# A layer's token choice: its sums on TensorE, six rounds to a sequence from the first sequence on, and the stages around it rearranged

### What is the reference?

```python
# second layer, expert part: each of 8 experts takes TOK/8 tokens by its gate, y = W2(silu(W1 x) * (W3 x)), weighted and added up
# third layer, mixer: scores of a window of 16 positions, softmax, weighted sum
score[t, k] = sum(v * tanh(w2 x[t + k - 7] + w1 x[t]))
# third layer, expert part: 8 experts of equal size; each in turn takes the C best tokens that are left
for e in range(E):
    s = jnp.where(taken, -jnp.inf, scores[:, e])
    _, idx = jax.lax.top_k(s, C)
    parts.append(idx)
    taken = taken.at[idx].set(True)
```

### What does the change do?

The third layer's choice starts with the first sequence and takes six slots with each. TensorE sums the comparisons themselves, in 32 matmuls of BF16 for a round, in place of VectorE's reduction and one matmul. The addition of a chunk is cut into halves. In the tail the turned weights and the outputs use two banks each. The bound of the scores is found by TensorE, not GpSimd.

Beside that, the second layer's experts move two copies from VectorE to ScalarE, list tokens in another order and build their one-hot tile block by block; the third layer's two normalizations become one phase that takes the second one's scale from the first one's variance; and the zeros of the band in DRAM are written during the second layer's mixer.

```diff
 def gathered_experts(...):
...
                 for e in range(E + 1):
                     if e < E:
                         turn(e)
-                    if e + 2 < E:
-                        list_tokens(e + 2)
-                    if e < E:
                         up(e, 0)
                     if e >= 1:
                         down(e - 1)
                     if e < E:
                         up(e, 1)
+                    if e + 2 < E:
+                        list_tokens(e + 2)
...
+                    act.activation(xt[:, e % 2, :], pt[:, :, :].rearrange("p b t -> p (b t)"), ACT.Copy).then_inc(xt_saved, 1)
...
+                    for j in range(GB):
+                        ins = act.activation(y[:, e % 2, j, :], py[:, j, :], ACT.Copy, scale=weight[:, e, j:j + 1])
...
-                    dve.tensor_tensor(place[:, e % 2, :, :], r.lane[:, e, :].unsqueeze(2).to_broadcast(full),
-                                      r.column[:, :].unsqueeze(1).to_broadcast(full), ALU.is_equal).then_inc(built, 1)
+                    for b in range(BLK):
+                        ins = dve.tensor_scalar(place[:, e % 2, b, :], r.column[:, :], r.lane[:, e, b:b + 1], None, ALU.is_equal)
+                    ins.then_inc(built, 1)
...
                 build(0)
+                find(0)
                 build(1)
-                find(0)
                 find(1)
                 build(2)
...
+def norm_and_norm(...):  # GpSimd's part; the normalized tokens are saved, turned, scaled again and routed in one pipeline
+                for g in range(GRP):
+                    r, t, var = first[:, g, :], second[:, g, :], mv[:, g, :, 1]
+                    pool.wait_ge(stats_ready, g + 1)
+                    link(pool.tensor_scalar(r, var, LN_EPS, None, ALU.add))
+                    link(pool.tensor_tensor(r, r, c.minus_half[:, :], ALU.pow))
+                    pool.tensor_tensor(t, r, r, ALU.mult).then_inc(first_ready, 1)
+                    pool.wait_ge(first_ready, g + 1)
+                    link(pool.tensor_tensor(t, t, var, ALU.mult))
+                    link(pool.tensor_scalar(t, t, LN_EPS, None, ALU.add))
+                    pool.tensor_tensor(t, t, c.minus_half[:, :], ALU.pow).then_inc(second_ready, 1)
...
 def layer2_mix_and_choose(...):
-    LEAD = 2
+    SLOTS = (2, 1, 2, 1)
+    CHOSEN = -(-TURNS * PER // sum(SLOTS))
+    LATE = BATCH // 2
+    def slots_at(m, n):
+        first = sum(SLOTS) * m + sum(SLOTS[:n])
+        return [divmod(k, PER) for k in range(first, first + SLOTS[n]) if k < TURNS * PER]
...
+        def turned_in(b):
+            return (pt if b < LATE else ps[b % 2])[:, :]
+        def out_in(b):
+            return po[:, :] if b < LATE else pp[b % 2][:, 0, :]
...
-                        pe.matmul(p_count[:, 0:T], c.ones[:, :], part[:, :], start=True, stop=True).then_inc(count_ready, 1)
+                        for b in range(BLK):
+                            ins = pe.matmul(p_count[:, 0:T], ones16[:, :], reached[:, b, :], start=(b == 0), stop=(b == BLK - 1))
+                        ins.then_inc(count_ready, 1)
...
+                    for n in range(CHUNKS):
+                        turns = slots_at(m, n)
+                        for e, s in turns[0:1]:
+                            count_over(e, s)
+                        if n == 0 and m + 2 < BATCH:
+                            project(m + 2)
+                        if m < BATCH:
+                            if n == 0 and m >= 2:
+                                pe.wait_ge(score_saved, m - 1)
+                            measure(m, n)
+                        for e, s in turns[1:]:
+                            count_over(e, s)
...
-                        step(dve.tensor_tensor(reached[:, :, :], mine.unsqueeze(1).to_broadcast(wide), thr[:, :].unsqueeze(2).to_broadcast(wide),
-                                               ALU.is_ge))
-                        dve.tensor_reduce(part[:, :], reached[:, :, :], AX.X, ALU.add).then_inc(part_ready, 1)
+                        wide = [P, BLK, T]
+                        dve.tensor_tensor(reached[:, :, :], mine.unsqueeze(2).to_broadcast(wide), thr[:, :].unsqueeze(1).to_broadcast(wide),
+                                          ALU.is_ge).then_inc(part_ready, 1)
...
                     for n in range(CHUNKS):
+                        turns = slots_at(m, n)
+                        for half in range(2):
+                            mine = turns if len(turns) == 1 else turns[half:half + 1]
+                            if mine and (half == 0 or len(turns) == 2):
+                                count_front(*mine[0])
+                            if n == 0 and half == 0 and 0 <= m - 1 < BATCH:
+                                save_scores(m - 1)
+                            if m + 1 < BATCH:
+                                add(m + 1, n, half)
+                            if mine and (half == 1 or len(turns) == 2):
+                                count_back(*mine[0])
...
-                    if m == BATCH:
+                    if m == CHOSEN:
                         places()
```

More of the change, by code:

```diff
@@ L325, in _, with norm_and_norm, rows, statistics @@
                         n.save_ch(act, g - late)
+def norm_and_norm(nc, c, st, norm_tok, gain, shift, cent, score, fetch, fetched, ready, ffn, ffn_fetched, landed):
+    E = cent.shape[1]
+    with ExitStack() as ctx:
+        mem = Memory(nc, ctx)
+        gate = mem.sb("n2_gate", [P, 3, GB, D])
+        stats = mem.sb("n2_stats", [P, GRP, GB, 6])
+        mv = mem.sb("n2_mv", [P, GRP, GB, 2])
+        first = mem.sb("n2_first", [P, GRP, GB])
+        second = mem.sb("n2_second", [P, GRP, GB])
+        bias = mem.sb("n2_bias", [P, GRP, GB])
+        again_ch = mem.sb("n2_again_ch", [P, 2, GB, P])
+        pt = [mem.psum(f"n2_pt{n}", [P, GB, P]) for n in range(2)]
+        pa = [mem.psum(f"n2_pa{n}", [P, GB, P]) for n in range(2)]
+        logits = mem.psum("n2_logits", [P, BLK, E])
+        names = ["n2_" + n for n in ("gate_ready", "stats_ready", "first_ready", "second_ready", "bias_ready", "norm_ready", "again_ready",
+                                     "turned", "again_turned", "ch_saved", "again_saved", "routed", "dve_step", "pool_step")]
+        with phase(nc, names, spent=landed) as (block, _, sems):
+            (gate_ready, stats_ready, first_ready, second_ready, bias_ready, norm_ready, again_ready, turned, again_turned, ch_saved,
+             again_saved, routed, dve_step, pool_step) = sems
+            def rows(g):
+                return slice(g * GB, (g + 1) * GB)
+            @block.sync
+            def _(sp):
+                for to, what in fetch:
+                    sp.dma_start(to, what).then_inc(fetched, 16)
+                for to, what in ffn:
+                    sp.dma_start(to, what).then_inc(ffn_fetched, 16)
+            @block.vector
+            def _(dve):
+                link = Chain(dve, dve_step)
+                def statistics(g):
+                    dve.wait_ge(gate_ready, g + 1)
+                    link(combine_group(dve, st, gate[:, g % 3, :, :], rows(g), link))
+                    for j in range(GB):
+                        ins = dve.bn_stats(stats[:, g, j, :], st.x[:, g * GB + j, :])
+                    link(ins)
+                    for j in range(GB):
+                        ins = dve.bn_aggr(mv[:, g, j, :], stats[:, g, j, :])
+                    ins.then_inc(stats_ready, 1)
+                def centre(g):
+                    dve.wait_ge(first_ready, g + 1)
+                    dve.scalar_tensor_tensor(bias[:, g, :], mv[:, g, :, 0], -1.0, first[:, g, :], ALU.mult, ALU.mult).then_inc(bias_ready, 1)
+                def scale(g):
+                    y = norm_tok[:, rows(g), :]
+                    dve.wait_ge(norm_ready, g + 1)
+                    dve.wait_ge(second_ready, g + 1)
+                    for j in range(GB):
+                        ins = dve.scalar_tensor_tensor(y[:, j, :], st.xn[:, g * GB + j, :], second[:, g, j:j + 1], gain, ALU.mult, ALU.mult)
+                    link(ins)
+                    dve.tensor_tensor(y, y, shift.unsqueeze(1).to_broadcast([P, GB, D]), ALU.add).then_inc(again_ready, 1)
+                for m in range(GRP + 2):
+                    if m < GRP:
+                        statistics(m)
+                    if 0 <= m - 1 < GRP:
+                        centre(m - 1)
+                    if m == 2:
+                        dve.wait_ge(*ready)
+                    if 0 <= m - 2 < GRP:
+                        scale(m - 2)
+                dve.wait_ge(routed, GRP)
+                dve.tensor_copy(score[:, :, :], logits[:, :, :].rearrange("p b e -> p e b"))
+            @block.gpsimd
+            def _(pool):
+                link = Chain(pool, pool_step)
+                for g in range(GRP):
[8 more added lines that the diff above has]
+                    pool.tensor_tensor(t, t, c.minus_half[:, :], ALU.pow).then_inc(second_ready, 1)
+            @block.tensor
+            def _(pe):
```

(158 more changed lines are left out.)

139 lines of the change are left out of this document (57 added, 82 removed).

### Where does the old version spend its time?

One profiled execution on the slowest core, in us unless ns is written; L12 is line 12 of the kernel. 1 busy time (PEld: TensorE's weight loads), 2 busy tenths in 40 slices (PEclk: granted clock), 3 DMA queues, 4 the chain that ended last, 5 costly groups with the idle time before them and its releaser, 6 DMA issues. The chain is left out here.

```text
span 2477.3 us, 43017 instructions
## 1 busy us (share of the span) xinstructions
PE 2052.9 (83%) x16486; PEld 1373.4 (55%) x16486; DVE 1398.5 (56%) x3332; ACT 1050.1 (42%) x2493; POOL 630.8 (25%) x692
## 2 busy tenths in 40 slices
PE   5989999977689997975527686644999999999798
PEld 2556666656556764543315354433666666666465
DVE  2027777634544444556358993023676767677577
ACT  3236656522335443210045432223666666666322
POOL 3017900011200001006751003124333333333100
PEclk9989999978679998986756565775899999999999
DMA  2062020021000001201260002121000000000000
GB/s 61 18 38 11 4 34 2 2 58 20 36 16 1 1 1 53 67 1 25 35 182 14 19 19 62 56 70 44 1 1 1 1 1 1 1 1 1 1 18 18
DMA packets 110330, 61.68 MB, mean 25 GB/s; under 512 B 65288, under 2 KB 104752, under 8 KB 108976
## 3 DMA queue, kind: packets, MB, share of 16 engines
q1 hardware_dynamic: 101728, 50.14, 8.9%
q0 software_dynamic: 7680, 8.40, 1.8%
q10 hardware_dynamic: 720, 0.40, 0.1%
HBM read 37.41 MB, written 21.50 MB: 24 GB/s over the span
## 5 line engine op out<-in xcount | busy, mean ns | idle before, releaser
L2767 ACT ACTIVATE l_prob<-l_ps,l_neg_max 128x128 f32<-128x128 f32 (+1 forms) x512 | 208.2, 419 | 45.1 <-DVE l_neg_max L2827 40.1
L1471 ACT ACTIVATE l0a_prob<-l0a_pst 128x1024 f32<-128x1024 f32 x128 | 131.0, 1024 | 119.9 <-PE l0a_pst L1389 119.9
L2652 POOL TENSOR_TENSOR l_prob<-l_prob,l_total 128x256 f32<-128x256 f32 x128 | 78.4, 612 | 373.2 <-DVE l_total L2835 373.2
L1522 DVE TENSOR_REDUCE l0a_peak<-l0a_ps 128x4 f32<-128x1024 f32 x128 | 156.2, 1221 | 16.0 <-PE l0a_ps L1384 13.9
L2823 DVE TENSOR_TENSOR l_ps<-l_ps,future 128x512 f32<-128x512 f32 x128 | 89.3, 698 | 109.0 <-PE l_ps L2698 109.0
L1384 PE MATMUL l0a_ps<-l0a_k,l0a_q 32*128 32x256 f32 x1024 | 146.5, 406 | 3.0 <-ACT l0a_prob L1471 2.5
L474 ACT ACTIVATE l0e_hidden<-l0e_ph,l0f_b 128x512 f32<-128x512 f32 x128 | 87.9, 687 | 141.5 <-PE l0e_ph L389 141.5
L1389 PE MATMUL l0a_pst<-l0a_q,l0a_k 32*128 32x256 f32 x1024 | 145.8, 400 | 0.2 <-ACT l0a_prob L1471 0.2
L399 PEld LDWEIGHTS l0e_py<-l0f_w,l0e_hidden 128*128 128x128 f32 x1024 | 119.6, 192 | 36.0 <-ACT l0e_hidden L474 32.0
L389 PE MATMUL l0e_ph<-l0f_h_ch,l0f_w 128*128 128x512 f32 x256 | 125.4, 604 | 11.9 <-PEq L43 11.9
L2653 POOL TENSOR_TENSOR l_prob<-l_prob,l_total 128x512 f32<-128x512 f32 x128 | 133.0, 1039 | 0.0
(11 more groups left out here) (487 smaller groups left out, 4877.7 us busy)
## 6 DMA issues: line engine op xcount, KB each, us to landing
l_band<-zero SPq DMA_DIRECT2D x16, 272.0 KB, 3.9
x_tok<-in_x_dram SPq DMA_DIRECT2D x2, 2048.0 KB, 8.2
l2f_w<-in_L_ffn_w_dram SPq DMA_DIRECT2D x2, 2048.0 KB, 9.8
l_rows<-l_band SPq DMA_DIRECT2D x16, 256.0 KB
l1f_w<-in_L_ffn_W_dram SPq DMA_DIRECT2D x3, 1024.0 KB, 7.0
gd_tri<-gp_tri SPq DMA_DIRECT2D x8, 256.0 KB, 2.0
l0f_w<-gd_tri SPq DMA_DIRECT2D x8, 256.0 KB, 13.2
gd_tri<-l0f_w SPq DMA_DIRECT2D x8, 256.0 KB, 9.2
```

Source lines behind the costliest of these rows:

```text
L1471: act.activation(prob[:, (n // 2) % 2, pair, :, :].rearrange("p g t s -> p g (t s)"), pst[:, :, :, :].rearrange("p g t s -> p g (t s)"), A ...
L1522: dve.tensor_reduce(to, ps[m % 2][:, :, :, :], AX.X, ALU.max, negate=True).then_inc(max_ready, 1)
L2767: act.activation(prob[:, m % 4, h, cols], ps[m % 2][:, h, cols], ACT.Exp, bias=neg_max[:, m % 4, h, t:t + 1], accum_out=total[:, m % 4, h, ...
```

### How fast was the old version?

| what | us |
|---|---|
| median of 3 runs (lowest, highest) | 2463.93 (2463.89, 2464.37) |
| profiled execution | 2479.12 |
| its span | 2477.3 |
| busy PE, DVE, ACT, POOL | 2052.9, 1398.5, 1050.1, 630.8 |
| stretch 1420 to 1440: busy PE, DVE, ACT | 15.89, 19.12, 5.52 of 20.00 |
| stretch 1540 to 1560: busy PE, DVE, ACT, POOL | 2.93, 0.00, 0.98, 12.83 of 20.00 |

### What was predicted before the run?

The prediction took VectorE to bound the mixing loop and GpSimd to pace the expert stage and joined norms. Loop +20, tail -32, experts -18 and norms -10 gave -40 us: 2424 us, range 2390 to 2448.

### Did it help?

New time over old: 0.9749, so faster.

The changed kernel took 2401.81 us (four runs, 2398.86 to 2402.67), the kernel before 2463.91: a ratio of 0.9749, with a 95% interval of 0.9732 to 0.9766. That is 62.1 us less; the forecast was 40 less, at 2424.

The account below looks back on a forecast made before the run.

Parts of the forecast that it names:

- the scatter is done before the tail: Third layer's mixer: with the choice over by the tenth sequence, GpSimd's scatter of tokens runs inside the loop, finished before the tail.
- the mechanism: Mixing loop: two rounds share one addition in halves of some 0.6 us, so the sum's latency of about 1.2 is uncovered.
- The loop's term: Third layer's mixing loop: 17 us for each of 9.3 sequences, then about 8 for 6.7; some 211 against 190, losing about 20.
- The tail's term: Third layer's mixer after the loop: scatter done earlier and two banks make it about 30 us instead of some 62; 32 less.
- The experts' term: Second layer's expert stage, paced by GpSimd: scatters start some 15 us earlier; 18 us less with fewer stalls.
- The normalizations' size: Third layer's two norms become one pass: 58 us becomes about 48, paced by GpSimd, whose roots double; 10 us less.

### Why the kernel is 62 us faster, and where the forecast's terms were off

**The main cause.** The largest single part of the gain is the second layer's expert stage, which fell by 27.1 us, from 160.8 to 133.7 in the profiles. Two of its changes are needed together: the order of lists and finding, and the one-hot tile built block by block. With only the old order put back the kernel took 2429.34 us, 27.5 more than the changed kernel's 2401.81. With only the tile built in one instruction again it took 2418.21, 16.4 more. The stage took 167.2 us with the old order, more than in the kernel before, and 151.6 with the one long instruction, so the two shares do not add up to the gain. The copies moved to ScalarE, and the listed values built in two instructions in place of five, stayed in both of these kernels; what they give was not run.

Of the rest, the third layer's mixer gave 16.7 us (239.3 to 222.6), the joined normalizations 9.9 (60.7 to 50.8), and 7.3 lie in stages whose code is not changed or hardly so. These four add up to the 61.0 us between the spans of the two executions (2461.0 and 2400.0).

**The choice's early end pays little beside TensorE's sums.** The forecast put a loss of 20 us in the mixing loop against a gain of 32 in the tail. The directions were right, but the two are one trade. With the choice moved back to the third sequence and four slots, and all else as changed, the loop fell from 199.2 to 171.0 us, the tail rose from 23.4 to 52.9, and the kernel took 2404.16 us, against 2401.81 with overlapping ranges of runs. With VectorE's reductions in both, the early choice is worth more: 2410.91 us with six slots from the first sequence on, 2420.93 with four from the third. A late choice leaves GpSimd's scatter at the end, 32 issues of about 1.25 us. An early one hides it and pays in the loop: 28.2 us with TensorE's sums, 18.7 with VectorE's. Of the 28.2, longer waits of VectorE for the sums are 9.7; the rest was not taken apart. The forecast's step that the scatter is done before the tail did not hold: its last issue came at 1493.25 us, 10.4 after the last tanh, though ahead of the last save at 1505.09.

**The sums on TensorE shorten the mixer most.** With four slots in both, giving the reductions back to VectorE raised the time from 2404.16 to 2420.93 us, and loop and tail together to 241.6, no less than the 239.3 of the kernel before. With six slots the same edit cost 9.1 us. The forecast saw the mechanism: the sum takes about 1.0 us, and two rounds that share an addition no longer cover it. VectorE waited 20.5 us for sums with six slots, 10.8 with four, and 0.9 with four and its own reductions. The loop's term was somewhat too large: it took 199.2 us where 211 was forecast, 11.3 more than before and not 20. From the first comparison to the end of the choice (1289.0 to 1435.2 us) it took 15.7 us for each of 9.3 sequences, where 17 was forecast. The rest of the loop took 47.7 us where some 54 was forecast at TensorE's lower clock; the granted clock there was 0.88 of full speed, so most of it ran at 2.4 GHz.

**The tail's term rested on a stall that a second profile does not show, and came close by luck.** The forecast took 16.90 us of idle ScalarE before one save as part of the tail's cost, and a tail of 62 us. A second profile of the unchanged kernel has no such wait: ScalarE's saves end at 1537 us, the scatter's last issue is at 1557, and the tail took 51.4 us. With the late choice, one bank and the old order of the tail together the scatter also ran beside the saves, without a stall; that kernel took 2404.21 us, so under a late choice the banks are worth nothing. The gain in the tail was 28.0 us where 32 was forecast, because the new tail was shorter than forecast as well, 23.4 us and not 30: two errors that nearly cancel. What the two banks give under the early choice was not run.

**The experts' term was under-sized: 18 us were forecast, 27.1 came.** The forecast was 15 us for an earlier start of the scatters and 3 for fewer stalls. From the last save of the mixer ahead, the first scatter started at 47.23 us in the second profile of before and at 35.67 in the changed kernel, 11.6 earlier. From the first scatter to the last it took 103.1 us before and 88.8 in the changed kernel, 14.3 less. In that stretch of the kernel before, four gathers or scatters that began beside the 4.5 us comparison with which VectorE builds a one-hot tile took 4.56 to 4.89 us in place of 0.94 to 1.62, which is 13.9 us of stalls; the changed kernel has none. One of them, in the second profile of before:

```profile
1164.36 4.49 DVE L2087 TENSOR_TENSOR l1x_place<-l1x_lane,l1x_column 128x4096 bf16<-128x4096 f32 x1
...
1165.45 4.89 POOL L1992 DMA_INDIRECT l1x_made<-l1x_y,l1x_token  x1 [0.30 <-issue]
```

The Trainium skill, page "SBUF — State Buffer", section "SBUF: two separate sides", says that VectorE and GpSimd share a pair of ports under an exclusive lock, which a VectorE instruction with two SBUF inputs holds to its end against a GpSimd operation that reads SBUF. The trace agrees with that rule: with the comparison of two tiles in one piece a scatter took 5.27 us beside a 4.42 us instruction; beside 32 short ones with one tile and a scalar column, 1.56 to 1.69. That edit changes the length and the inputs of the instruction at once, so no run shows which of the two frees GpSimd.

**The normalizations' size came out as forecast**, 9.9 us for 10: one pass of 50.8 us in place of two in 60.7. That GpSimd paces it, as the forecast had it, is not shown: in the first 32.1 us of the pass VectorE was busy for 29.2 and GpSimd for 25.7. The two passes were not put back in a run.

**What stays open.** The 7.3 us outside: 3.0 ahead of the expert stage, where the profiles of the changed kernels alone spread by 4.5, and 4.3 behind the mixer, where they took 890.8 to 895.0 us and the second profile of before 898.0. Why is not settled. The cause of the stall in the first profile is not settled either.

### What carries over to other kernels?

Where GpSimd issues gathers and scatters, look at what VectorE runs beside them: here 32 short instructions with one tile and a scalar column, longer in sum than the one they replace (6.7 us against 4.4), let the slower engine through and were worth 16 us. With the old order of the lists they bring no gain that shows: there the stage was 6.4 us longer than in the kernel before, its other changes included. Moving a chain of rounds to an earlier place is a trade between the stage that it leaves and the one that it enters; try the old place again once the chain itself has been made cheaper, since here the two differed by 10 us with VectorE's reductions and by 2 with TensorE's sums. If a profiled execution is much longer than the timed runs, a wait in it with no engine behind it is better looked for in a second profile before it is put into a sum.

### What was not expected of the hardware?

TensorE's granted clock in the loop differs between two kernels that do the same sums. From 1340 to 1440 us the changed kernel shows 0.50, the lower level of 1.2 GHz throughout; with the late choice and four slots the mean is 0.74, so part of that stretch ran at 2.4 GHz. The stretches hold different stages of the loop, and no run tells what made the difference. Busy us of each engine with its instructions, granted clock, DMA share and GB/s, first the changed kernel, then the late choice:

```profile
1340.00:1440.00 100.00, 78.07 (x1158) 50.38 (x1161) 80.83 (x279) 29.50 (x40) 0.00 (x0) 0.50 0.05 13
```

```profile
1340.00:1440.00 100.00, 85.45 (x1266) 55.77 (x1270) 91.37 (x299) 44.65 (x64) 0.00 (x0) 0.74 0.09 24
```

TensorE had been busy for 78.07 of the 100 us at the lower clock and for 85.45 of them at the higher mean. VectorE was busy for 80.83 and 91.37. The small matmuls of the sums took about the same in both kernels, a mean of 174 ns with six slots and 173 with four.
